# Graph convolution in a four-layer GNN kernel: edges sorted by source and gathered, in place of a scatter that accumulates in DRAM

## The edit

The graph convolution no longer scatters. `sort_edges` packs each edge in one word (`1 << 30 | src << 13 | dst`), reads it as a positive float32 and sorts 128 x 1,664 keys on the chip with a bitonic network: VectorE takes a min and a max for each step; steps whose partner lies in another partition are made after TensorE has transposed the 13 tiles of 128 x 128 and ScalarE has copied them out of PSUM; directions are set by signs. `src_windows` cuts the sorted list in windows by blocks of the source. `gcn_gather` gathers 128 rows of the normalised features by `dst` from a DRAM table, sums a window by a one-hot matmul and adds it to its source's block in SBUF, which already holds the self loop's term. The four DRAM accumulators, their clearing and adding back are gone. In the attention layers the last chunks of 16 windows take separate places of the buffers (`PLACES`), and the preparation of the next chunk is spread over their four groups. `degrees` keeps its counts in `S.edges_of`. Renamed arguments are left out below.

```diff
--- before.py
+++ after.py
+REUSED = (2 * LOOPS - 2, 2 * LOOPS - 1, 2 * LOOPS - 1, 2 * LOOPS)
+PLACES = ((0, 0), (1, 0), (1, SHORT), (0, 0))
...
-                for k in range(GROUP):
-                    act.dma_start(in_dram(T.acc[k])[:, 0:NB],
-                                  bc(zero[:, None, :], [P, NB, D])).then_inc(acc_cleared, 16)
             @block.tensor
...
-def gcn_scatter(nc, S, T, y, zero, cleared):
...
+def sort_edges(nc, S, T, src, dst):
...
+    groups = ((0, 8), (8, CHUNKS))
...
+        keys = [sb(f"keys{r}", [P, SF]) for r in range(2)]
...
+        by_chunk = lambda r: keys[r][:].rearrange("p (c e) -> p c e", e=P)
+        in_bank = lambda first, c: S.bank[first + c // QUAD][:, c % QUAD * P:(c % QUAD + 1) * P]
...
+            @block.vector
+            def _(dve):
+                V = nc.vector
+                st = Steps(dve, dved)
+                def compare(lo, hi, to_lo, to_hi):
+                    st.mark(V.tensor_tensor(to_lo, lo, hi, ALU.min))
+                    st.mark(V.tensor_tensor(to_hi, lo, hi, ALU.max))
+                def halves(t, d):
+                    v = t.rearrange("p (n t d) -> p n t d", t=2, d=d)
+                    return v[:, :, 0], v[:, :, 1]
+                def low_steps(r, first, a, b):
+                    for j in range(first, -1, -1):
+                        lo, hi = halves(keys[r][:, a * P:b * P], 1 << j)
+                        to_lo, to_hi = halves(keys[1 - r][:, a * P:b * P], 1 << j)
+                        compare(lo, hi, to_lo, to_hi)
+                        st.wait()
+                        r = 1 - r
+                    return r
+                def high_steps(r, level):
+                    for m in range(level - 1, -1, -1):
+                        x, y, d = keys[r], keys[1 - r], 1 << m
+                        whole = SF // (2 * d) * (2 * d)
+                        if whole:
+                            compare(*halves(x[:, 0:whole], d), *halves(y[:, 0:whole], d))
+                        pairs = max(0, SF - whole - d)
+                        if pairs:
+                            lo, hi = slice(whole, whole + pairs), slice(whole + d, SF)
+                            compare(x[:, lo], x[:, hi], y[:, lo], y[:, hi])
+                        alone = slice(whole + pairs, min(whole + d, SF))
+                        if alone.start < alone.stop:
+                            st.mark(V.tensor_copy(y[:, alone], x[:, alone]))
+                        st.wait()
+                        r = 1 - r
+                    return r
+                def change_signs(r, level, a, b):
+                    st.then(V.tensor_tensor(by_chunk(1 - r)[:, a:b], by_chunk(r)[:, a:b],
+                                            bc(flip[:, level, a:b].unsqueeze(2), [P, b - a, P]), ALU.mult))
...
+                dve.wait_ge(loaded, 32)
+                raw = keys[1][0:RAW_P, 0:RAW_C].bitcast(I32)
+                st.then(V.tensor_scalar(raw, raw, SRC_SHIFT, None, ALU.logical_shift_left))
+                st.then(V.tensor_scalar(raw, raw, KEY_BASE, None, ALU.bitwise_or))
+                st.then(V.tensor_tensor(keys[0][0:RAW_P, 0:RAW_C].bitcast(I32), raw, part[0:RAW_P, :], ALU.bitwise_or))
+                change_signs(0, 0, 0, CHUNKS)
+                r = 1
+                for k in range(1, LOW_BITS + 1):
+                    lo, hi = halves(keys[r][:], 1 << (k - 1))
+                    to_lo, to_hi = halves(keys[1 - r][:], 1 << (k - 1))
+                    compare(lo, hi[:, :, ::-1], to_lo, to_hi[:, :, ::-1])
+                    st.wait()
+                    r = low_steps(1 - r, k - 2, 0, CHUNKS)
+                for a, b in groups:
+                    change_signs(r, 1, a, b)
+                    dve.sem_inc(across, 1)
+                for level in range(1, TOP + 1):
+                    assert r == at_turn[level - 1]
+                    dve.wait_ge(evicted, 2 * level)
+                    r = high_steps(r, level)
+                    dve.sem_inc(along, 1)
+                    for n, (a, b) in enumerate(groups):
+                        dve.wait_ge(turned_in, 2 * (level - 1) + n + 1)
+                        end = low_steps(1 - r, LOW_BITS - 1, a, b)
+                        if level < TOP:
+                            change_signs(end, level + 1, a, b)
+                        dve.sem_inc(across, 1)
+                    r = end
+                assert r == at_turn[TOP]
+            @block.scalar
+            def _(act):
+                for level in range(1, TOP + 1):
+                    for n, (a, b) in enumerate(groups):
+                        act.wait_ge(back, 2 * (level - 1) + n + 1)
+                        for c, e in banks(a, b):
+                            last = nc.scalar.copy(keys[at_turn[level - 1]][:, c * P:e * P],
+                                                  S.bank[QUAD + c // QUAD][:, 0:(e - c) * P])
+                        last.then_inc(evicted, 1)
+                    r = (at_turn[level - 1] + level) % 2
+                    for n, (a, b) in enumerate(groups):
+                        act.wait_ge(turned, 2 * (level - 1) + n + 1)
+                        for c, e in banks(a, b):
+                            last = nc.scalar.copy(keys[1 - r][:, c * P:e * P], S.bank[c // QUAD][:, 0:(e - c) * P])
+                        last.then_inc(turned_in, 1)
+            @block.tensor
+            def _(pe):
+                for level in range(1, TOP + 1):
+                    r = at_turn[level - 1]
+                    for n, (a, b) in enumerate(groups):
+                        pe.wait_ge(across, 2 * (level - 1) + n + 1)
+                        for c in range(a, b):
+                            last = nc.tensor.transpose(in_bank(QUAD, c), keys[1 - r][:, c * P:(c + 1) * P], S.ident[:])
+                        last.then_inc(back, 1)
+                    r = (r + level) % 2
+                    pe.wait_ge(along, level)
+                    for a, b in groups:
+                        for c in range(a, b):
+                            last = nc.tensor.transpose(in_bank(0, c), keys[r][:, c * P:(c + 1) * P], S.ident[:])
+                        last.then_inc(turned, 1)
...
+def src_windows(nc, S, T):
...
+            @block.gpsimd
+            def _(pool):
+                nc.gpsimd.iota(wid[:], pattern=[[1, WPP]], base=0, channel_multiplier=WPP,
+                               allow_small_or_imprecise_dtypes=True).then_inc(made, 1)
+                nc.gpsimd.memset(zeros[:], 0.0).then_inc(made, 1)
+                pool.wait_ge(indexed, 1)
+                table = T.sorted.rearrange("(r c) -> r c", c=P)
+                for j in range(WPP):
+                    nc.gpsimd.indirect_dma_start(
+                        out=line[:, j * P:(j + 1) * P], out_offset=None, in_=table,
+                        in_offset=bass.IndirectOffsetOnAxis(ap=idx[:, j:j + 1].bitcast(U32), axis=1),
+                    ).then_inc(gathered, 16)
...
+                shape = [P, WPP, P]
+                st.then(V.tensor_copy(bw[:].rearrange("p (j e) -> p j e", e=P), bc(blk[:, :, None], shape)))
+                dve.wait_ge(gathered, 16 * WPP)
+                st.mark(V.tensor_scalar(part[:], line[:], (1 << SRC_SHIFT) - 1, None, ALU.bitwise_and))
+                st.then(V.tensor_scalar(line[:], line[:], KEY_BASE - 1, None, ALU.bitwise_and))
...
+                for n in range(2 * WPP):
+                    k, j = divmod(n, WPP)
+                    dve.wait_ge(turned, n + 1)
+                    V.tensor_copy((S.srel, S.dst_i)[k][:].rearrange("e (p j) -> e j p", j=WPP)[:, j, :],
+                                  S.bank[1 + n % 7][:, 0:P]).then_inc(taken, 1)
+                dve.wait_ge(taken, 2 * WPP)
+def gcn_gather(nc, S, T, y, y_kept):
...
-        earlier = sb("earlier", [P, GROUP * P], BF16)
-        n_earlier = sb("n_earlier", [P, GROUP])
         idx = sb("idx", [P, SLOTS, GROUP], I32)
+        rows = sb("rows", [P, SLOTS, GROUP, D])
+        dist = sb("dist", [P, 2, GROUP * P], BF16)
+        hot = sb("hot", [P, 2, GROUP * P])
+        idx_made, dist_made, hot_made, sum_out, added, passed = (
+            sem(n) for n in ("idx_made", "dist_made", "hot_made", "sum_out", "added", "passed"))
+        got = [sem(f"got{s}") for s in range(SLOTS)]
+        ROUND = 16 * GROUP
         with nc.Block() as block:
             @block.gpsimd
             def _(pool):
+                pool.wait_ge(y_kept, 16)
                 with pool.Fori(0, N_IT) as i:
                     for s in range(SLOTS):
                         g = i * SLOTS + s
                         pool.wait_ge(idx_made, g + 1)
+                        pool.wait_ge(sum_out, g * GROUP + GROUP)
+                        pool.sem_inc(passed, 1)
                         for k in range(GROUP):
                             nc.gpsimd.indirect_dma_start(
+                                out=rows[:, s, k], out_offset=None, in_=T.y,
```

(121 more changed lines are left out.)

224 lines of the change are left out of this document (150 added, 74 removed).

## What the kernel has to compute

```python
deg = jnp.zeros((N,), dtype=x.dtype).at[src].add(1.0)      # edges of each source node
dinv = deg ** (-0.5)                                       # self loops are appended after this
coef = dinv[src_sl] * dinv[dst_sl]
msg = x[dst_sl] * coef[:, None]                            # 200,000 + 6,250 rows of 256
agg = jax.ops.segment_sum(msg, src_sl, num_segments=N)     # sum by SOURCE
return jax.nn.relu(agg @ W.T + b)
...
e = jax.nn.leaky_relu(el[src] + er[dst], NEG_SLOPE)        # attention, twice, sums by dst
...
msg = feat[src] * a[:, :, None]
rst = jax.ops.segment_sum(msg, dst, num_segments=N)
```

## The kernel as it stood

| What | Value |
|---|---|
| Profiled execution | 8,823.26 us, span 8,821.3 us |
| GpSimd (POOL) busy | 5,753.7 us, 65% |
| TensorE (PE) busy | 5,410.8 us, 61% |
| VectorE (DVE) busy | 4,988.8 us, 57% |
| ScalarE (ACT) busy | 2,541.6 us, 29% |
| Attention, matmul of one window (L1632) | mean 514 ns |
| Attention, one-hots on ScalarE (L1415, L1419) | 389 ns a window, 630 ns for four |
| TensorE product of the scatter's windows (L679) | mean 608 ns |
| 128x512 eviction on ScalarE (L640, L636) | 589 and 585 ns |

### Profiler output for the unedited kernel

The page is one execution under the profiler, slowest core; times in us unless marked ns, Lnnn a source line. Parts: engine busy times, 40 slices in busy tenths (PEclk is TensorE's granted clock), DMA queues, the critical chain, the costliest instruction groups (busy, mean ns, idle before and its releaser), DMA issues. The chain is left out here.

```text
span 8821.3 us, 121661 instructions
## 1 busy us (share of the span) xinstructions
PE 5410.8 (61%) x23385; PEld 3965.4 (45%) x23386; DVE 4988.8 (57%) x11662; ACT 2541.6 (29%) x6153; POOL 5753.7 (65%) x4993
## 2 busy tenths in 40 slices
PE   2766666666666664496466666666636666666663
PEld 1544444444444443386344444444424444444442
DVE  5833333333333332414577777777757777777777
ACT  0022222222222221032243444343323444444432
POOL 1088888888888886200377777777527777777761
PEclk7576666666666666798777777777767777777777
DMA  5066666666666666700444444444434444444452
GB/s 176 2 68 70 70 70 70 70 70 70 70 70 70 70 70 94 115 10 0 135 130 130 135 132 134 130 135 130 100 110 131 133 132 131 135 131 135 130 122 92
DMA packets 528451, 876.32 MB, mean 99 GB/s; under 512 B 92073, under 2 KB 410087, under 8 KB 514824
## 3 DMA queue, kind: packets, MB, share of 16 engines
q0 software_dynamic: 415248, 671.63, 42.1%
q1 hardware_dynamic: 80988, 169.61, 5.4%
q10 hardware_dynamic: 31932, 32.61, 1.1%
HBM read 601.72 MB, written 273.41 MB: 99 GB/s over the span
## 5 line engine op out<-in xcount | busy, mean ns | idle before, releaser
L1377 POOL DMA_INDIRECT gat_g_feat<-feat_table,gat_g_idx x3232 | 3077.6, 952 | 1805.8 <-issue 944.9
L586 POOL DMA_INDIRECT acc<-gcn_msg,gcn_idx x1616 | 2545.5, 1575 | 501.0 <-issue 404.7
L1632 PE MATMUL bank<-gat_g_feat,gat_g_hot 128*128 128x260 f32 x6464 | 2288.2, 514 | 911.2 <-DVE gat_g_feat L1532 645.7
L1632 PEld LDWEIGHTS bank<-gat_g_feat,gat_g_hot 128*128 128x128 f32 x6464 | 1552.3, 255 | 1392.7 <-issue 1050.6
L1552 DVE TENSOR_TENSOR acc<-bank,acc 128x260 f32 x3232 | 1376.6, 426 | 572.1 <-PE bank L1632 212.4
L679 PE MATMUL bank<-acc,gcn_spread 128*128 x3232 | 1396.8, 608 | 380.3 <-ACT gcn_spread L636 380.3
L1415 ACT ACTIVATE gat_g_dist<-row,rel 128x128 bf16<-128x128 f32 x3232 | 1030.6, 389 | 1652.5 <-PE bank L1632 1640.4
L679 PEld LDWEIGHTS bank<-acc,gcn_spread 128*128 128x128 f32 x3232 | 943.5, 305 | 656.7 <-issue 462.7
L625 DVE TENSOR_SCALAR gcn_idx<-gcn_pick,gcn_spare 128x4 int32<-128x4 f32 x404 | 92.8, 230 | 1805.5 <-POOLq L585 1792.0
L1532 DVE TENSOR_TENSOR gat_g_feat<-gat_g_feat,bank 128x1024 f32<-128x1024 f32 x808 | 978.4, 1211 | 8.0 <-ACT gat_g_feat L1401 8.0
L640 ACT COPY gcn_msg<-bank 128x512 f32<-128x512 f32 x808 | 434.3, 589 | 1797.8 <-POOLq L585 1684.3
(11 more groups left out here) (330 smaller groups left out, 5007.7 us busy)
## 6 DMA issues: line engine op xcount, KB each, us to landing
gat_g_rel_rows<-rel_table SPq DMA_DIRECT2D x104, 1024.0 KB
gat_g_feat<-feat_table,gat_g_idx POOLq DMA_INDIRECT x3232
acc<-gcn_msg,gcn_idx POOLq DMA_INDIRECT x1616, 3.8
acc<-zero ACTq DMA_DIRECT2D x4, 6400.0 KB, 41.5
acc<-acc POOLq DMA_DIRECT2D x40, 640.0 KB, 9.7
feat_table<-table SPq DMA_DIRECT2D x5, 1300.0 KB, 5.4
feat_table<-acc SPq DMA_DIRECT2D x5, 1300.0 KB, 5.4
x_table<-acc SPq DMA_DIRECT2D x1, 6400.0 KB, 20.3
```

What stands on the lines that cost most here:

```text
L586: nc.gpsimd.indirect_dma_start(out=T.acc[k], in_=msg[:, s, k], in_offset=None, compute_op=ALU.add, out_offset=bass.IndirectOffsetOnAxis(ap ...
L1377: nc.gpsimd.indirect_dma_start(out=feat[:, q, k], out_offset=None, in_=T.feat, in_offset=bass.IndirectOffsetOnAxis(ap=idx[:, q, k:k + 1].b ...
L1632: nc.tensor.matmul(S.bank[k][:, 0:ROW], hot[:, g % 2, k * P:(k + 1) * P], feat[:, q, g * GROUP + k], start=True, stop=True).then_inc(sum_o ...
```

## On the chip

Change in run time: -6.7%.

The kernel after takes 8,230.25 us (median of 4, 8,227.6 to 8,232.91) against 8,820.52 us before (median of 4): a ratio of 0.933, 95% interval 0.9318 to 0.9342. The profiled execution took 8,232.91 us, its span is 8,230.9 us.

What follows compares the result with a forecast made beforehand. GpSimd was taken to bound both the scatter and the new gather loop. Terms: -3,035 + 2,030 + 470 + 65 - 90 = -560, with 25 us more from attention 8,819 - 585 = 8,235; predicted 8,230 us, range 8,120 to 8,340.

Steps and rivals of the forecast that it cites:

- main term: Graph convolution: 1,616 scatter windows of 3,035 us replaced by a gather loop of 2,030 us, both paced by GpSimd.
- The loop bound by GpSimd: New gather loop: GpSimd, not matmuls or one-hots, sets the pace at 1.255 us a window, 2,030 us in all.
- feared round of semaphores: Rival in the gather loop: semaphore waits set the pace, 2.3 us a window, about 9,900 us in total; chance 3%.
- The sort: Serial on-chip sort of the edges added before the gather loop: 470 us with loading and storing.
- Loading and storing: Within the sort: moving the edges in and out, included in its 470 us; some 15 us.
- compare steps: Within the sort: 171 steps, each a min and a max at 0.98 us each, 335 us.
- the split of 77 steps: Within the sort: making the 77 low compare steps in two groups adds some 12 us.
- exposed transposes and copies: Within the sort: 11 levels each expose 13 transposes and three or four copies, 7 to 8 us, 85 in all.
- The window tables: Added between sort and gather loop: 13 gathers, some fifteen passes and 26 transposes, 65 us.
- Adding the four accumulators back: After the scatter: adding back the DRAM accumulators, for which VectorE's feed idles, goes away; 90 us gained.
- The clearing of the four accumulators: Before the scatter: clearing the DRAM accumulators; the prediction had no term for its removal.
- The short chunks at the end of an attention layer: End of each attention layer: keeping short chunks apart gives back 10 to 15 us a layer, 25 in all.

## Afterwards

### Why the prediction was right

The forecast was 8,230 us; its six terms add up to -585 (8,819 less 585 is 8,234, written as 8,235 there), and the measured difference is -590. The main term and its mechanism were right. That the total fits so closely (8,230.25 us) is luck: four terms were off by 16 to 31 us and one of 39 us was left out, and they cancel. One of them, for the end of the attention layers, rests on a wait that doesn't set the time.

**Main cause, right.** GpSimd paced the scatter, and the gather frees it of the addition that the scatter's transfers carried. Its instruction went from a median of 1,540 ns to 946, the gap before it stayed at 0.30 us, and 1,616 windows went from 3,036 us (3,035 forecast) to 2,019. Two runs show that it is the addition: with it taken out of the old scatter alone, the instruction's median fell to 960 ns and the kernel took 7,935.0 us, 885 less; with it put into the new gather alone, the instruction rose to a mean of 1,550 ns and the kernel took 9,201.6 us, 971 more. Each row cut to half its bytes with the addition kept left the median at 1,540 ns, so the bytes don't explain it. In both directions the addition brought 96 more DMA packets for each transfer; whether GpSimd pays for these or for something else of the addition is open. Without the addition the old scatter still took 1.33 us a window and the gather 1.25, some 130 us in all, because some of its instructions were longer; what made them so, no run shows. The Trainium skill, Perfetto Trace Analysis, section "DMA Instruction — SWDGE (GPSIMD)", says that such an instruction's profiled end is when the descriptors have been generated, not when the data has moved; the duration that didn't move when the bytes were halved agrees.

**The loop bound by GpSimd, right.** I took 1.255 us a window from the attention stage; it was 1.249. The feared round of semaphores (sums, indices, one-hots, matmul) does not show: GpSimd's gaps are 0.30 us, and when the addition made each gather 604 ns longer, the loop grew by all of it, 976 us.

**The sort, 470 forecast, 492 measured; made a second time it put off what follows by 472.** The miss lies mainly ahead of the steps. Loading and storing were given some 15 us, but 39 us pass from the last normalised row to the first sign pass, and the store takes 5 more. In these 39 us VectorE makes the table of signs (12 us) and idles 19 us for the first load of the edges, which was issued behind the store of the normalised rows; in the second sort it idles 0.8 us there. Within the steps two misses partly cancel. The compare steps were put too low: a pair of min and max over 832 columns starts every 1.99 us, not 1.96, and in two groups of 512 and 320 columns the step takes 2.26 us, so the split of 77 steps costs 21 us and not 12. The exposed transposes and copies were put too high, 61 us in place of 85.

**The window tables, 65 forecast, 49 measured.** For the tables that cut the sorted list in windows I counted some fifteen passes, 13 gathers and 26 transposes, and priced them generously.

**Adding the four accumulators back, 90 forecast, 67 measured.** VectorE's wait for the sums is gone, but it now waits 17.8 us for the load of x, a wait that the kernel before didn't have.

**The clearing of the four accumulators, a step that missed.** I had no term for it, so took it as hidden behind the degrees. In the kernel before, ScalarE's queue was held for 54 us by the issue of four transfers of 6.4 MB, and the block of the edge preparation could not end before; 39 us of that were exposed. With the clearing put back into the kernel after, the first gather comes 38.5 us later and the kernel takes 8,276.9 us. The Trainium skill, DMA: Bandwidth & Descriptors, section "Issuing engines are not separate DMA queues", says that initiating a DMA costs sequencer time that is usually small beside the transfer. Here the issue of four took 54 us, while moving 25.6 MB at the 347 GB/s that the DMA engines reached during it takes 74 us (an estimate), so it was not small, and the measurement decides.

**The short chunks at the end of an attention layer, a step whose mechanism failed.** I forecast 25 us gained by giving them separate places, from 17 gathers in 40 us where 32 would fit. With this part of the change alone the kernel took 8,825.8 us against 8,819.7, so nothing was gained. GpSimd's pause there was not the limit: the next chunk's preparation, through VectorE, TensorE and ScalarE, takes 26 to 28 us per 16 windows, longer than their 20 us of gathers. With places apart the gathers end 4.9 us earlier, the long pause is as long as before (15.9 us) and is ended by the copy of the next indices, and the layer doesn't end earlier. With the preparation spread over the groups, the last chunk's takes 11.7 us from its scan to the first weighing in place of 7.1; the two halves of this part, the places and the spreading, were not run apart.

### What to carry to other kernels

- Price an indirect transfer by GpSimd's own row for that form: here the median is 946 ns (gather) or 960 (scatter) without an addition and 1,549 or 1,540 with one, and with an addition 512 bytes a row cost the scatter as much as 1,024. With 1,616 of them, 540 us of sorting and indexing still paid for dropping the addition.
- A queue that only issues transfers can still hold a block's end: look at the issue's own length, not only at whether the data is needed. And before buffers are freed earlier, ask whether the wait would end with the buffer or with the indices behind it.
- Six terms can add up right while most are off; cutting both traces at the same instructions is what tells. The same holds for a run that prices a part: the sort made twice cost 484 us by the time and 472 by the start of what follows it.

### What the runs showed that was not expected

- The issue of a large transfer was short for the first and long behind others: of the four clearings one took 0.4 us and the longest 18.8; a load of the edge list took 14.36 us to issue behind a 6.4 MB store and 0.27 us without one.
- The scatter with its addition taken out ran at 1.33 us a window, though each transfer waits for the landing of the one before on its accumulator. TensorE was busy for 68% of that stretch against 62% in the scatter that adds, and its granted clock was 0.85 against 0.67, both between its two levels (1.2 and 2.4 GHz); the median of its product was 379 ns against 634. Why the clock is higher, no run separates.
- In a stretch of 600 us of that run, every scatter instruction longer than 1.0 us (110 of 451) ran beside three bf16 steps of VectorE; the new gather loop has no such steps, and its 1,616 instructions lie between 940 and 963 ns. No run tests whether the one causes the other.
